# One block with direct waits, a doubled split buffer, the bias spread over the experts' loop, and score contractions of 48 and 50 rows

### What does this kernel compute?

```python
x = L0_attn_target                                  # 8 x 512 tokens x 256
xn = layernorm(x)
# s: attention, 16 heads of 16 features, causal
qkv = xn @ w_qkv
scores = q k^T / 4, causal mask, softmax
s = layernorm((softmax @ v) @ w_proj + b_proj + xn) * g1 + be1
# g: top-1 mixture of 8 experts, 256 -> 512 -> 256
p = softmax(xn @ gate_w.T);  e = argmax(p);  top = max(p)
top = top / (top + 1e-8)
y = (gelu(xn @ expert_w1[e]) @ expert_w2[e]) * top
g = silu(layernorm(y) * g2 + be2)
out = x + s * g
```

### What was edited?

All three blocks become one: each engine runs its part of tokens, routing, experts and attention in turn, and semaphores take the place of the barriers. The split halves move from a part of `ends` to a doubled buffer in `work`. The two loads of expert weights have a semaphore each, and TensorE waits for w2 only ahead of the first second-layer product. GpSimd issues the first four loads of sorted rows. The bias is added in 32 pieces of one tile, one in each step of the experts' loop from step 4 on, all on VectorE. The rows of the maximum move from partition 96 to 48, and the zero rows and their memset are gone. The diff, without changes of indentation and cut:

```diff
-        @block.sync
-        def _(sp):
+    def tokens_sync(sp):
...
-            for s in range(2):
-                sp.wait_ge(v_stored[s], 16 * B // 2)
...
-    halves = ends[:, 2 * W:4 * W].bitcast(F16).rearrange("p (i a n) -> p i a n", i=4, a=2)
+    halves = work[:, 2 * W:6 * W].bitcast(F16).rearrange("p (s i a n) -> p s i a n", s=2, i=4, a=2)
...
-    split_stored = [sem(f"split_stored_{i}") for i in range(4)]
+    split_stored = [[sem(f"split_stored_{s}_{part}") for part in range(PARTS)] for s in range(2)]
...
-    with nc.Block() as block:
-        @block.sync
-        def _(sp):
+    def routing_sync(sp):
...
-                    sp.dma_start(split_qk[n, part], halves[:, part]).then_inc(split_stored[part], 16)
-                sp.dma_start(w2_sb[...], ...).then_inc(experts_loaded, 16)
+                sp.dma_start(split_qk[n, part], halves[:, s, part]).then_inc(split_stored[s][part], 16)
+            sp.dma_start(w2_sb[...], ...).then_inc(w2_loaded, 16)
...
-            sp.wait_ge(rows_loaded, 16 * 6)
...
# routing, GpSimd
             pool.wait_ge(zero_stored, 16 * PIECES)
+        pool.wait_ge(xn_kept, B)
             pool.wait_ge(slots_made, 1)
...
# routing, TensorE
+        pe.wait_ge(xt_kept, KC * B)
             project(0, 0, 0)
+        project(0, 0, 1)
+        pe.wait_ge(v_kept, 4 * B)
             pe.wait_ge(oh_ready, 1)
...
# routing, ScalarE
+        act.wait_ge(xn_kept, B)
+        act.wait_ge(scaled, 1)
...
-                        at_least(act, split_stored[part], 16 * (2 * i + s))
+                    at_least(act, split_stored[s][part], 16 * i)
...
# routing, VectorE
+        dve.wait_ge(v_kept, 4 * B)
...
+    def work_emptied(eng):
+        for s in range(2):
+            eng.wait_ge(v_stored[s], 16 * B // 2)
+            for part in range(PARTS):
+                eng.wait_ge(split_stored[s][part], 16 * B // 2)
+        eng.wait_ge(routed, 1)
...
# experts
+    FIRST_BIAS = 4
     def add_bias(eng, n):
-        now = XN[:, n * TT:(n + 1) * TT, 0:D]
+        now = XN[:, bass.ds(n, 1), 0:D]
...
-        nc.gpsimd.memset(env["work"][64:96], 0.0).then_inc(rows_emptied, 1)
-        pool.wait_ge(rows_emptied, 1)
+        for n in range(RING):
+            load_rows(pool, Pos(0, n), rows_first)
...
-            if known is not None and known + AHEAD < B // 2:
-                add_bias(g_, known + AHEAD)
...
+                if known == 1:
+                    pe.wait_ge(lo_done, PARTS * B)
+                    pe.wait_ge(env["w2_loaded"], 16 * E)
...
-        pe.wait_ge(env["experts_loaded"], 16 * 2 * E)
+        pe.wait_ge(lo_done, PARTS * (B - 1))
+        pe.wait_ge(routed, 1)
...
-        dve.wait_ge(env["experts_loaded"], 16 * 2 * E)
+        dve.wait_ge(env["w1_loaded"], 16 * E)
+        dve.wait_ge(env["zero_stored"], 16 * env["PIECES"])
+        dve.wait_ge(routed, 1)
+        dve.wait_ge(scattered, 16 * NT)
...
-            if known is not None and known + AHEAD < B // 2:
-                add_bias(v, B // 2 + known + AHEAD)
+            if known is None or FIRST_BIAS <= known < FIRST_BIAS + NT:
+                add_bias(v, p.n - FIRST_BIAS)
...
# attention
-    M_ROW = 96
+    M_ROW = KROWS
...
-        for stack in (q_stack, k_stack):
-            sp.dma_start(stack[KROWS:64], all_heads(no_row)).then_inc(unit_loaded, 16)
-        sp.wait_ge(unit_loaded, 16 * 3)
+        sp.wait_ge(unit_loaded, 16)
...
+            tokens_tensor(pe)
+            routing_tensor(pe)
             experts_tensor(pe)
+            pe.wait_ge(rows_loaded, ROWS_LOADED)
             bodies(pe, body)
```

More of the change, by code:

```diff
@@ L400, in tokens_and_routing, with turn @@
-    halves = ends[:, 2 * W:4 * W].bitcast(F16).rearrange("p (i a n) -> p i a n", i=4, a=2)
+    def tokens_sync(sp):
+        per_turn = 2 * TT
+        sp.dma_start(XN[:, 0:per_turn, 0:D], x_rows[:, 0:per_turn]).then_inc(x_loaded, 16)
+        sp.dma_start(wqkv_sb[:, :, 0:3 * D], env["w_qkv"].rearrange("(k p) n -> p k n", p=P)).then_inc(w_loaded, 16)
+        with nc.allow_non_contiguous_dma("the gate's weights, transposed: 8 KB"):
+            for k in range(KC):
+                sp.dma_start(wqkv_sb[:, k, 3 * D:], env["gate_w"][:, k * P:(k + 1) * P].rearrange("e p -> p e")).then_inc(gate_loaded, 16)
+        sp.dma_start(XN[:, per_turn:NT, 0:D], x_rows[:, per_turn:NT]).then_inc(x_rest_loaded, 16)
+        w1_parts = env["w1"].rearrange("e (k p) h -> p e k h", p=P)
+        sp.wait_ge(zero_made, 1)
+        zero_rows = sorted_x.rearrange("(n p r) d -> n p (r d)", n=PIECES, p=P)
+        def turn(i):
+            for s in range(2):
+                n = 2 * i + s
+                sp.wait_ge(v_kept, 4 * (n + 1))
+                sp.dma_start(v_all[n], v_st[:, s]).then_inc(v_stored[s], 16)
+                sp.dma_start(zero_rows[n], zero).then_inc(zero_stored, 16)
+                sp.dma_start(w1_sb[:, bass.ds(n, 1)], w1_parts[:, bass.ds(n, 1)]).then_inc(w1_loaded, 16)
+        assert E == B
+        for n in range(B, PIECES):
+            sp.dma_start(zero_rows[n], zero).then_inc(zero_stored, 16)
+        turns(sp, turn)
@@ new lines, in tokens_gpsimd, with turn @@
+    def tokens_gpsimd(pool):
+        chain = Chain(pool, pool_chain)
+        g = nc.gpsimd
+        g.memset(minus_half[:], -0.5).then_inc(consts_made, 1)
+        chain(g.memset(ident[:], 0.0))
+        chain(g.affine_select(out=ident[:], in_=ident[:], compare_op=ALU.not_equal, fill=1.0, base=0,
+                              pattern=[[-1, P]], channel_multiplier=1))
+        g.tensor_copy(ident_h[:], ident[:])
+        g.tensor_copy(ident_b[:], ident[:])
+        g.memset(ones[:], 1.0).then_inc(consts_made, 1)
+        g.memset(unit[:], MAX_UNIT)
+        chain(g.memset(mask_b[:], 0.0))
+        g.affine_select(out=mask_b[:], in_=mask_b[:], compare_op=ALU.is_ge, fill=MASKED, base=0,
+                        pattern=[[-1, P]], channel_multiplier=1)
+        chain(g.memset(before[:], 1.0))
+        g.affine_select(out=before[:], in_=before[:], compare_op=ALU.is_ge, fill=0.0, base=-1,
+                        pattern=[[1, P]], channel_multiplier=-1)
+        g.iota(from_i, [[-1, E]], base=E, channel_multiplier=0)
+        chain(g.iota(tile_i, [[1, MT]], base=0, channel_multiplier=0))
+        g.tensor_copy(from_e, from_i)
+        g.tensor_copy(tile_f, tile_i).then_inc(consts_made, 1)
+        pool.wait_ge(consts_made, 3)
+        def turn(i):
+            for s in range(2):
+                n = 2 * i + s
+                wait_alone(pool, mv_ready, n + 1, consts_made, 3)
+                g.tensor_scalar(rstd[:, s], mv[:, s, :, 1], EPS, None, ALU.add).then_inc(pool_chain, 1)
+                pool.wait_ge(pool_chain, n + 1 + chain.n)
+                g.tensor_tensor(rstd[:, s], rstd[:, s], minus_half[:], ALU.pow).then_inc(rstd_ready, 1)
+            for s in range(2):
+                n = 2 * i + s
+                wait_alone(pool, xn_ready, TT * (n + 1), consts_made, 3)
+                g.tensor_copy(XN[:, bass.ds(n * TT, TT), 0:D], xn[:, s]).then_inc(xn_kept, 1)
+        turns(pool, turn)
+        g.memset(v_aug[:], 1.0).then_inc(v_ones_made, 1)
@@ new lines, in tokens_scalar, with turn @@
+    def tokens_scalar(act):
+        a = nc.scalar
+        def turn(i):
+            for s in range(2):
+                n = 2 * i + s
+                at_least(act, v_ready, 2 * (n - 1))
+                for k in range(KC):
+                    act.wait_ge(xt_ready, KC * n + k + 1)
+                    a.activation(xT[:, s, k, :], psum[:, 2 * s + k, :], ACT.Copy).then_inc(xt_done, 1)
+            for s in range(2):
+                n = 2 * i + s
+                for k in range(KC):
+                    a.activation(xT_kept[:, bass.ds(n, 1), k, :], psum[:, 2 * s + k, :].rearrange("p (o n) -> p o n", o=1), ACT.Copy).then_inc(xt_kept, 1)
+            for s in range(2):
+                n = 2 * i + s
+                at_least(act, v_stored[s], 16 * i)
+                for half in range(2):
+                    act.wait_ge(v_ready, 2 * n + half + 1)
+                    tiles = slice(2 * half, 2 * half + 2)
+                    both = psum[:, V_BANK + 2 * half:V_BANK + 2 * half + 2, :]
+                    a.activation(v_st[:, s, tiles, :], both[:, :, 0:D], ACT.Copy).then_inc(v_kept, 1)
+                    a.activation(logits[:, bass.ds(n * TT + 2 * half, 2), :], both[:, :, D:D + E], ACT.Copy).then_inc(v_kept, 1)
+        act.wait_ge(w_loaded, 16)
+        a.activation(sq, wqkv_sb[:, :, 0:2 * D], ACT.Square).then_inc(sq_made, 1)
+        turns(act, turn)
@@ new lines, in tokens_tensor, with turn @@
+    def tokens_tensor(pe):
+        t_ = nc.tensor
+        pe.wait_ge(consts_made, 3)
+        pe.wait_ge(sq_made, 1)
+        for k in range(KC):
+            last = t_.matmul(psum[:, 7, :], ones[:], sq[:, k, :], start=(k == 0), stop=(k == KC - 1))
+        last.then_inc(norm_ready, 1)
+        pe.wait_ge(gate_loaded, 16 * KC)
+        def turn(i):
+            for s in range(2):
+                n = 2 * i + s
```

(224 more changed lines are left out.)

289 lines of the change are left out of this document (15 added, 274 removed).

### What did one profiled run look like?

The page is one execution under the profiler, slowest core; times in us unless marked ns, Lnnn a source line. Parts: engine busy times, 40 slices in busy tenths (PEclk is TensorE's granted clock), DMA queues, the critical chain, the costliest instruction groups (busy, mean ns, idle before and its releaser), DMA issues.

```text
span 675.4 us, 15527 instructions
## 1 busy us (share of the span) xinstructions
PE 607.0 (90%) x4350; PEld 380.0 (56%) x4351; DVE 490.0 (73%) x1195; ACT 384.3 (57%) x785; POOL 393.3 (58%) x700
## 2 busy tenths in 40 slices
PE   4895999189999999969999999999999999999962
PEld 2683444089988888844445545455455555554521
DVE  5742734565577777779777888888889888988625
ACT  2571234213333333317778697796977968869851
POOL 5440476568888888872322564565555645556563
PEclk9996999679999999988999999999999999999987
DMA  8898499742422222211212223323233132321203
GB/s 261 286 345 246 151 355 323 238 73 76 135 63 65 70 67 62 63 40 32 66 40 81 62 75 95 103 68 99 71 94 101 59 98 71 103 90 30 82 14 125
DMA packets 60954, 77.29 MB, mean 114 GB/s; under 512 B 8786, under 2 KB 49138, under 8 KB 60914
## 3 DMA queue, kind: packets, MB, share of 16 engines
q1 hardware_dynamic: 57842, 68.39, 32.7%
q0 software_dynamic: 3072, 8.41, 3.9%
HBM read 44.59 MB, written 31.36 MB: 112 GB/s over the span
## 4 chain that ended last, share of the span: by engine, by line
PE 45%; POOL 13%; ACT 10%; issue 8%; DVE 6%; DMA 6%; POOLq 1%; DVEq 0%; ACTq 0%; SPq 0%
PE psum L1005 11%; PE psum L990 10%; PE psum L972 7%; ACT region L1084 6%; DMA split_qk<-ends 5%; PE psum L1042 4%; POOL factor L678 4%; POOL ends L688 3%; POOL factor L682 3%; PE psum L973 3%; PE psum L449 2%; PE psum L716 2%; PE psum L1024 2%; DVE mx L1137 2%; PE psum L725 2%
## 5 line engine op out<-in xcount | busy, mean ns | idle before, releaser
L1084 ACT ACTIVATE region<-psum,scales 128x512 f32<-128x512 f32 (+1 forms) x384 | 220.5, 615 | 67.5 <-PE psum L990 63.7
L1137 DVE TENSOR_REDUCE mx<-psum 128x1 f32<-128x512 f32 (+3 forms) x512 | 225.3, 483 | 44.1 <-PE psum L973 39.8
L1235 POOL TENSOR_SCALAR_AFFINE_SELECT region<-region 128x384 f32<-128x384 f32 x128 | 68.0, 531 | 159.7 <-ACT region L1084 159.7
L972 PE MATMUL psum<-work 96*128 96x512 f16 (+3 forms) x512 | 143.0, 307 | 6.1 <-DVE mx L1137 5.7
L990 PE MATMUL psum<-work 98*128 98x512 f16 (+3 forms) x512 | 133.0, 302 | 5.6 <-ACT region L1084 3.4
L973 PE MATMUL psum<-mask_b,ident_b 128*128 128x128 bf16 x512 | 100.8, 223 | 0.0
L1005 PE MATMUL psum<-region,v_aug 128*32 128x512 f32 (+3 forms) x1024 | 96.3, 449 | 2.3 <-POOL region L1237 2.0
L990 PEld LDWEIGHTS psum<-work 98*128 98x128 f16 x512 | 44.5, 97 | 82.0 <-ACT region L1084 73.9
L725 PE MATMUL psum<-region,ends 128*128 x312 | 73.9, 380 | 0.1
L753 ACT ACTIVATE ends<-ends 128x256 f32<-128x256 f32 x39 | 16.3, 417 | 98.1 <-POOL ends L690 98.1
L972 PEld LDWEIGHTS psum<-work 96*128 96x128 f16 x512 | 50.6, 99 | 28.3 <-DVE mx L1137 11.3
(11 more groups left out here) (143 smaller groups left out, 999.1 us busy)
## 6 DMA issues: line engine op xcount, KB each, us to landing
region<-in_w SPq DMA_DIRECT2D x16, 512.0 KB, 6.5
split_qk<-ends SPq DMA_DIRECT2D x32, 256.0 KB, 4.9
work<-split_qk SPq DMA_DIRECT2D x128, 64.0 KB, 2.3
sorted_x<-ends SPq DMA_DIRECT2D x10, 514.0 KB, 6.3
ends<-sorted_x SPq DMA_DIRECT2D x39, 128.5 KB, 2.1
sorted_g<-ends SPq DMA_DIRECT2D x39, 128.0 KB, 1.7
v_all<-work SPq DMA_DIRECT2D x8, 512.0 KB, 5.1
work<-split_qk SPq DMA_DIRECT2D x32, 128.0 KB, 2.4
```

What stands on the lines that cost most here:

```text
L972: t_.matmul(psum[:, bank, col:col + n], q_stack[0:M_ROW, h, i * P:n], k_stack[0:M_ROW, h, 0:n], start=True, stop=False)
L1084: a.activation(probs[:, slot, c * T:c * T + n], psum[:, EXP_BANK + (FILLS * h + c) % 2, 0:n], ACT.Exp, scale=scales[:, 2:3]).then_inc(exp_ ...
L1137: last = v.tensor_reduce(mx[:, i, h:h + 1], psum[:, MAX_BANK + c, col:col + (i + 1) * P], axis=AX_X, op=ALU.max)
L1235: g_.affine_select(out=three, in_=three, compare_op=ALU.is_ge, fill=0.0, base=0, pattern=[[0, 3], [1, P]], channel_multiplier=-1)
```

### How fast was the old version?

| | |
|---|---|
| time, median of 3 runs | 675.56 us (674.03 to 677.61) |
| span of the profiled execution | 675.4 us |
| busy: TensorE, VectorE, GpSimd, ScalarE | 607.0, 490.0, 393.3, 384.3 us |
| chain that ended last, by engine | TensorE 45%, GpSimd 13%, ScalarE 10%, issue 8%, VectorE 6%, DMA 6% |
| one store of v (512 KB), issue to landing | 5.1 us |
| one store of split halves (256 KB), issue to landing | 4.9 us |

### What happened to the run time?

The changed kernel took 1019.43 us (median of 4 runs, 1009.92 to 1025.83) against 676.59 us before (median of 4): a ratio of 1.50, interval 1.487 to 1.512. The run of 1025.83 us counts as slow and is left out of the ratio, which compares fast runs. The kernel is slower by half, where 656 us was forecast.

A forecast was written before the change was run, and what follows sets the result against it. It took attention as bound by TensorE (98% busy, clock 0.99) and unchanged, with the gain in front: 6 + 15 - 2 = about 19 us, giving 656 us, range 645 to 668.

The forecast's parts named there:

- I take 0 there: Attention, bound by TensorE at clock 0.99: contractions falling from 96 and 98 rows to 48 and 50 change the time by 0.
- The way to a slower time that the prediction named: Attention: 48-row products as another tiling, some 0.06 us a switch, 8 a head over 128 heads, 61 us; 718 us, slower 0.10.
- the forecast of 19 us: Front and experts' loop together: 6 + 15 - 2, about 19 us gained.
- an earlier start without the barrier: Front, after the tokens: without the wait for v's last store, routing starts about 6 us earlier.
- hidden-layer work moved ahead of the landing of w2: Front, before the first second-layer product: work needing w1 alone runs under the loads; nearly all 15 us go.
- the bias in the experts' loop: Experts' loop: 32 additions of a third to half a microsecond on VectorE, mostly hidden; 2 us charged.
- the doubled buffer: Split stage in front: two buffers alone buy little, as DMA engines are 92% busy at 306 GB/s.

### Why was the prediction wrong?

**The main cause: the score products of 48 and 50 rows in attention.** Two losses came with them. TensorE's granted clock stayed at its lower level, and TensorE started the next product about 0.10 us later at each change between a product of at most 64 rows and one of more.

The changed kernel's attention ran at a granted clock of 0.50 (1.2 GHz) from 450 to 900 us where the kernel before had 0.99 (nearly all at 2.4 GHz), and took 681.0 us and not 337.2, from its first to its last product for the maxima. That is 343.8 us more. Attention also starts 17.4 us earlier (275.0 and not 292.4 us), and what follows its last product for the maxima takes 6.4 us more; together that is the spans' difference of 332.8 us. With 96 and 98 rows put back and all the rest as changed, the kernel took 664.8 us; with the rows alone changed in the kernel before, it took 1024.1 us. In a kernel with the zero rows still in place, reading 48 and not 96 rows in only one of the two products took 875.6 us and not 664.8. The rows left out hold zeros: they add nothing to the sums, but reading them brings the time back.

**The step that failed: "I take 0 there".** The prediction read attention as bound by TensorE at a clock of 0.99, saw that the columns stay the same, and priced fewer rows at nothing. For the duration of one product at a given clock this is right. In a stretch of the changed kernel from 431 to 450 us the clock was 1.00; the first two lines are its products there, the third is the 96-row product of the kernel before from 300 to 600 us (groups by form: count | busy us, mean ns of one | idle before):

```profile
L978 PE MATMUL psum<-mask_b,ident_b 128*128 128x128 bf16 x22 | 5.0, 229 | 0.0
...
L977 PE MATMUL psum<-work 48*128 48x512 f16 x6 | 2.3, 378 | 0.0
```

```profile
L972 PE MATMUL psum<-work 96*128 96x512 f16 x115 | 44.9, 391 | 3.1 <-DVE mx L1137 2.7
```

At full clock the 48-row product of 512 columns takes 378 ns; the 96-row one took 391. The Trainium skill, "TensorE: Matmul & The Clock Gate", section "Why this matters for your kernels", says that a single matmul over 32 rows takes the same time as one over 128. For the duration of one product at equal clock this trace agrees. Attention did not cost 0 all the same, for two reasons: when the next product may start, and whether the clock is granted.

**The start of the next product.** The durations of products overlap, so what TensorE gets done is read from start to start. The same five products at full clock, first with 96 and 98 rows (the changed kernel with the rows put back; start us, us, what), then with 48 and 98. L981 is the scores for the maximum, L982 the mask, L999 the transposed scores:

```profile
453.86 0.33 PE L981 MATMUL psum<-work 96*128 96x384 f16 x1
454.02 0.22 PE L982 MATMUL psum<-mask_b,ident_b 128*128 128x128 bf16 x1
454.08 0.22 PE L981 MATMUL psum<-work 96*128 96x128 f16 x1
454.14 0.22 PE L982 MATMUL psum<-mask_b,ident_b 128*128 128x128 bf16 x1
454.20 0.38 PE L999 MATMUL psum<-work 98*128 98x384 f16 x2
```

```profile
656.13 0.33 PE L981 MATMUL psum<-work 48*128 48x384 f16 x1
656.40 0.23 PE L982 MATMUL psum<-mask_b,ident_b 128*128 128x128 bf16 x1
656.56 0.23 PE L981 MATMUL psum<-work 48*128 48x128 f16 x1
656.72 0.23 PE L982 MATMUL psum<-mask_b,ident_b 128*128 128x128 bf16 x1
656.79 0.38 PE L999 MATMUL psum<-work 98*128 98x384 f16 x2
```

From the product of 384 columns to the mask it is 0.16 and 0.27 us, from the mask to the next product for the maxima 0.06 and 0.16, from that one to its mask 0.06 and 0.16, and from the mask to the 98-row product 0.06 and 0.07. So each change between 48 rows and more costs about 0.10 us, in both directions, and a change between 128 and 98 rows costs nothing. With 64 and 66 rows the same starts lie 0.26, 0.17, 0.15 and 0.07 us apart (from 652.19 us on): 64 rows act as 48 do, 66 as 98 do. The boundary lies between 64 and 66 rows. The changed kernel itself, at full clock, has 0.26 us from its 48-row product of 384 columns (436.51 us) to the mask and 0.16 from the mask to the next 48-row product.

The trace of the changed kernel has 1190 such changes in attention, 9.3 a head; with 48 and 98 rows there are 8 a head, and with 96 and 98 none. At 0.10 us each the 1190 come to some 120 us, an estimate. The pace with 48 and 98 rows at full clock (236 products for the maxima in 200 us, against 293 with 96 and 98) gives 84 us for 8 changes a head (the 512 of them would take 434 us and not 349), so some 98 for 9.3. So roughly 100 of the 343.8 us are changes, and the larger part, some 240, is the clock. No run separates the two for 48 and 50 rows.

**The way to a slower time that the prediction named was there, and was not all.** It said that a 48-row product might count as another tiling of the array and pay some 0.06 us at each of 8 switches a head against the 128-row mask, 718 us in all, and it gave a slower kernel a chance of one in ten. Such a price is what the starts show, at 0.10 us and 9.3 a head. The prediction read its 0.06 us ahead of the products with v; in the kernel before, these start 0.15 us after the mask ahead of them (407.04 to 407.19 us) where a score product starts 0.06 after it. What it had no term for is the clock, which made the greater part of the loss.

**Idle time that the profile shows does not explain the clock.** Windows of the changed kernel around the end of its full-clock stretch:

```profile
447.00:450.00 3.00, 3.00 (x29) 1.17 (x22) 2.42 (x6) 1.74 (x3) 2.61 (x7) 1.00 0.41 145
450.00:453.00 3.00, 3.00 (x16) 1.01 (x18) 2.25 (x7) 2.60 (x5) 1.11 (x3) 0.73 0.44 128
453.00:456.00 3.00, 3.00 (x14) 0.57 (x7) 0.31 (x2) 0.69 (x1) 0.29 (x2) 0.50 0.02 6
```

The clock falls from 1.00 to 0.50 while the profile has TensorE busy 3.00 of 3.00 us before and after, and the kernel before held 0.99 with TensorE busy 294.73 of 300 us. The same section of the Trainium skill advises against idle gaps between bursts to avoid a drop in mid-kernel. That bears on the drop at the hand-over, which the kernels with 96 and 98 rows have as well (0.50 from 285 to 290 us in the one with the rows put back, after windows in which TensorE was busy 2.21 and 2.75 of 5 us) and get over within some 10 us. No gap that the profile shows stands ahead of this one. The profile's ends of matmuls are modelled, though, and its busy time covers the 0.10 us of each change, and whether the array stands still in them is not seen. The kernels with such changes are those whose clock stayed down; that the changes are the reason, and not the rows themselves, is not shown.

**The front: the forecast of 19 us was near for the start of attention, too high for the whole.** It was made of about 6 us for an earlier start without the barrier, 15 us for hidden-layer work moved ahead of the landing of w2, and minus 2 us for the bias in the experts' loop. Measured: the scatters begin 8.2 us earlier (67.3 and not 75.5 us), the first second-layer product starts 19.1 us earlier (126.1 and not 145.2), and attention's first product 17.4 us earlier, so the loop between them grew by 1.7 us; the 32 additions of the bias have a mean of 435 ns. With the rows put back attention starts at 276.1 us, 16.3 us earlier, and takes the same 337.2 us as before; the span is 14.8 us shorter, since the end behind attention's last maxima is 1.5 us longer. The time was 664.8 us against 678.4 of the kernel before beside it, ratio 0.978: 13.7 us gained where 19 were forecast, and within the range of 645 to 668. What the doubled buffer brought by itself no run shows: from 75 to 100 us the DMA engines were 92% busy at 306 GB/s before, and they moved 357 GB/s after. GpSimd's 32 scatters, one each 1.27 us, are what sets the first load of rows now.

### What carries over to other kernels?

When a stage is bound by TensorE, read the granted clock as a result that the change may alter, not as a constant, above all when a change takes rows out of a contraction. Judge a product by when the next one starts and not by its duration alone: here products of at most 64 rows were no longer, but each change between them and larger ones cost 0.10 us. Rows of zeros cost nothing in the length of a product here, and with them the clock was back at its upper level within some 10 us and no such change arose; taking them out as waste doubled the time of the stage. When products that nobody touched get longer (here by a factor of 1.28 and 1.58), look at the clock first, and change the suspected operand alone in the old kernel before blaming the large part of the change.

### What did the runs show of the hardware that was not expected?

- A change between a product of at most 64 rows (48, 50 and 64 tried) and one of more (66, 96, 98 and 128 tried) delays the next start by about 0.10 us at full clock; between score and mask products on the same side no such delay shows. A similar one stands ahead of the products with v, which have 128 rows and 32 columns, in the kernel before too (0.15 us after the mask against 0.06).
- The number of rows in a contraction moved the granted clock with the columns, the order and the sums the same: 96 and 98 rows 664.8 us at a mean clock of 0.974, 64 and 66 rows 825.8 us at 0.856, 48 and 98 rows 875.6 us at 0.791, 48 and 50 rows 1019.4 us at 0.656 (the clock of the profiled run). It is no matter of the sum of rows: 130 did better than 146, and at full clock these two kernels keep the same pace (233 and 236 products for the maxima in 200 us).
- In one loop with the same work in each pass, the clock can hold at 0.50 for some 330 us and then at 1.00 for the remaining 210 (48 and 98 rows, rise near 611 us). With 64 and 66 rows it rose for some 20 us near 436 us, fell, and rose for good near 515 us. What sets off the rise was not found.
- The rows that made the difference held only zeros, so the loss does not come from the values in them. Whether non-zero values would act otherwise was not tried.
